# A token scatter in a mixture-of-experts layer: two scatters per dense step instead of three, from step 14, and a GpSimd drain behind the last

### What is the reference?

```python
x = x + xattn(layernorm(x), ctx, ...)          # attention, self and cross
h = layernorm(x).reshape(-1, 256)              # T = 2048 rows
logits = h @ router_w                          # 8 experts
top_logits, top_indices = jax.lax.top_k(logits, 2)
scores = jax.nn.softmax(top_logits, axis=-1)
flat_idx = top_indices.reshape(-1)
sorted_pos = jnp.argsort(flat_idx, stable=True)
permuted = h[sorted_pos // 2]                  # rows sorted by expert
for e in range(8):                             # 256 -> 2*512 -> 256
    g, u = jnp.split(permuted @ w1[e], 2, axis=-1)
    out = where(expert_ids == e, (silu(g) * u) @ w2[e], out)
combined = (unpermute(out).reshape(T, 2, 256) * scores[..., None]).sum(axis=1)
shared = silu(h @ w_gate) * (h @ w_up) @ w_down   # 256 -> 1024 -> 256
x = x + combined + shared
```

### What does the change do?

The wait ahead of scatter i (i = 0 to 31, over both slots) was for gu_done to reach i // 3 + 16, that is 16 to 26. It becomes i // 2 + 14, that is 14 to 29. Behind the wait for all 32 scatters, GpSimd runs one drain instruction.

```diff
                     for t in range(NT):
-                        pool.wait_ge(s["gu_done"], (NT * slot + t) // 3 + 16)
+                        pool.wait_ge(s["gu_done"], (NT * slot + t) // 2 + 14)
                         pool.indirect_dma_start(xbuf[:, :],
                                                 bass.IndirectOffsetOnAxis(ap=pos[:, slot, t:t + 1], axis=0),
                                                 xn[:, t, :].bitcast(U32), None).then_inc(s["scattered"], 16)
                 pool.wait_ge(s["scattered"], 16 * 2 * NT)
+                pool.drain()
                 pool.wait_ge(s["x_out"], 16 * NGT)
```

### What does the profiler show before the change?

How to read it: one execution, slowest core, us unless ns; L and a number is a source line. 1 busy time by engine, 2 the same in 40 slices (tenths; PEclk the granted TensorE clock), 3 DMA queues, 4 the chain that set the end, 5 groups by cost and what they waited for, 6 DMA issues and landing times.

```text
span 1015.1 us, 21692 instructions
## 1 busy us (share of the span) xinstructions
PE 948.4 (93%) x7240; PEld 675.8 (67%) x7240; DVE 797.5 (79%) x1706; ACT 736.3 (73%) x1364; POOL 451.4 (44%) x673
## 2 busy tenths in 40 slices
PE   5478999999999999999999999999998899999992
PEld 2366777777777777777777777766555566666661
DVE  7678999999999999999999999976995654444441
ACT  6868888888888888888888898853655455555551
POOL 5224565465465455555555555511066113333332
PEclk9789999999999999999999999999999899999997
DMA  9923301001001001001001001214367513433321
GB/s 267 248 71 77 63 28 43 27 27 43 27 28 43 27 27 43 27 28 43 27 28 42 27 27 44 89 52 163 109 204 228 193 33 48 74 49 52 44 32 21
DMA packets 37162, 70.35 MB, mean 69 GB/s; under 512 B 4032, under 2 KB 25152, under 8 KB 36928
## 3 DMA queue, kind: packets, MB, share of 16 engines
q1 hardware_dynamic: 27600, 54.39, 16.8%
q0 software_dynamic: 9456, 14.59, 8.5%
HBM read 55.52 MB, written 18.68 MB: 73 GB/s over the span
## 4 chain that ended last, share of the span: by engine, by line
PE 65%; DMA 15%; issue 6%; DVE 6%; ACT 4%; POOL 1%; POOLq 0%; SPq 0%; ACTq 0%; DVEq 0%
PE b_pj L329 22%; DMA out<-xn 13%; PE b_sc L355 10%; PE b_tr L345 8%; PE b_o L382 7%; PE b_acc L419 5%; PE b_pt L372 3%; PE b_pj L1321 2%; PE b_o L1366 2%; PE b_tr L1321 1%; DMA prob<-in_w_all 1%; PE b_sc L1321 1%; PE b_pj L1254 1%; DMA wload<-in_ffw 1%; DVE a L1640 1%
## 5 line engine op out<-in xcount | busy, mean ns | idle before, releaser
L664 POOL TENSOR_TENSOR root<-vareps,neghalf 128x4 f32<-128x4 f32 (+1 forms) x128 | 174.5, 1363 | 10.0
L657 POOL TENSOR_TENSOR var<-ssq,unit 128x4 f32<-128x4 f32 (+1 forms) x128 | 53.3, 416 | 252.2 <-DVE ssq L496 252.2
L329 PE MATMUL b_pj<-w_hi,xq 128*128 128x512 f16 x384 | 147.4, 384 | 1.8 <-DVE xq L647 1.5
L329 PE MATMUL b_pj<-w_lo,xq 128*128 128x512 f16 x384 | 146.6, 382 | 0.0
L430 ACT ACTIVATE sq<-b_pj 128x512 f32<-128x512 f32 x192 | 114.3, 596 | 43.5 <-PE b_pj L329 40.9
L496 DVE TENSOR_REDUCE ssq<-sq 128x4 f32<-128x512 f32 x192 | 130.1, 678 | 11.8 <-ACT sq L430 11.8
L507 DVE TENSOR_TENSOR nrm<-raw,rstd 128x512 f32<-128x512 f32 x192 | 128.2, 668 | 1.1 <-POOL rstd L668 0.8
L1230 POOL DMA_INDIRECT out<-xn x39 | 60.6, 1554 | 153.4 <-DMA out<-xn 104.7
L355 PEld LDWEIGHTS b_sc<-kT,qT 128*128 128x128 f32 x1024 | 122.0, 192 | 5.0 <-ACT qT L456 0.3
L355 PE MATMUL b_sc<-kT,qT 128*128 128x64 f32 x1024 | 122.3, 273 | 0.0
L345 PE MATMUL b_tr<-ident,nrm 128*128 128x128 f32 x768 | 116.6, 275 | 5.1 <-DVE nrm L507 4.9
(11 more groups left out here) (314 smaller groups left out, 2258.5 us busy)
## 6 DMA issues: line engine op xcount, KB each, us to landing
nst<-in_ffw SPq DMA_DIRECT2D x40, 512.0 KB, 3.7
wload<-in_ffw SPq DMA_DIRECT2D x20, 512.0 KB
xbuf<-zero SPq DMA_DIRECT2D x39, 129.0 KB, 2.8
xn<-xbuf SPq DMA_DIRECT2D x9, 516.0 KB, 4.1
x_sb<-in_x SPq DMA_DIRECT2D x4, 512.0 KB, 13.6
wproj<-in_ctxT SPq DMA_DIRECT2D x1, 2048.0 KB, 10.4
xhl<-in_w_all SPq DMA_DIRECT2D x4, 512.0 KB, 20.8
wproj<-in_wprojT POOLq DMA_DIRECT2D x4, 512.0 KB, 5.8
```

The source lines that it names most:

```text
L329: last = pe.matmul(o, x, w[kind][:, k, at:at + BANK], start=(k == 0 and n_ == 0), stop=(k == KT - 1 and n_ == len(terms) - 1))
L664: pool.tensor_tensor(root[:, r % 2, c, :], vareps[:, r % 2, c, :], neghalf[:, 0:1].unsqueeze(2).to_broadcast(shape), ALU.pow).then_inc(s[" ...
```

### What were the times without the change?

| | before |
|---|---|
| median of three runs | 1008.35 us (1007.67 to 1011.25) |
| the profiled execution's own time | 1016.82 us |
| its span in the profile | 1015.1 us, mean granted clock 0.982 |
| PE, DVE, ACT, POOL busy over the span | 93%, 79%, 73%, 44% |
| scatters (L1222) | 32, the median 963 ns, starting from 740.4 to 790.6 us |
| one dense step on PE where nothing disturbs it | 2.59 us gate and up, 1.31 us down |
| window 760 to 784 us | PE busy 24.00 us, DMA share 0.82, PEclk 1.00 |
| window 784 to 791 us | PE busy 0.54 us, DMA share 0.29, PEclk 0.75 |
| first gather transpose of the expert tiles on PE (L1241) | 813.2 us |
| result scatters (L1230) | 39, from 828.2 to 1004.0 us, landing 3.8 us after issue |

### What did the forecast say?

TensorE was taken to bound the dense steps. Removing the hole would win 8.4 us, about 1.5 come back, some 7 stay; without the hole, 0 to 3 us are lost. Weighed at under even odds: 1005.5 us, range 999.5 to 1011.

### Did it help?

The edit hardly moved the run time (-0.37%).

The kernel takes 1003.86 us, the median of 20 runs (1002.85 to 1008.16). The kernel before took 1007.76 us in 20 runs beside them (1006.84 to 1011.32). The medians are 3.90 us apart, which is 0.39%. The ratio given with the runs, which is not formed from the two medians, is 0.9963, with a 95% interval of 0.9953 to 0.9972. The profiled execution took 1003.78 us, with a span of 1002.0 us. The profile of before had a span of 1015.1 us, so the two profiles differ by 13.1 us and the medians of the timed runs by 3.9. Most of what the profiles show is thus not the effect of the change, and the reading has to find the 3.9 us in them.

A forecast was written before the change was run, and what follows sets the result against it.

The forecast's parts named there:

- the likeliest class: Whole kernel: time within 0.5% of before, chance 0.50, against 0.36 for faster and 0.14 for slower.
- costs nothing: GpSimd's new drain behind the scatters: falls into a stretch where GpSimd idles 36 us, at no cost.
- The wider spacing of the scatters: Dense steps: two scatters per 3.90 us; if this removes the hole, last projection ends at 803.6 us, some 7 us won.
- a hole of 6.46 us: TensorE in the dense steps, during slot 1's scatters: gap of 6.46 us, whole disturbance 8.4 us.
- the clock lost behind it: TensorE after the hole: down projection 2.74 instead of 1.31 us, gate part 1.84 instead of 1.30; 1.43 + 0.54 us.
- a burst of scatters every 1.27 us: Slot 1's scatters, back to back: read as holding up an engine and so making the 6.46 us hole.
- the 8.5 us between the profiled execution and the median: 1016.82 against 1008.35 us: about the hole's size, so most timed runs may not have it and nothing is won.
- nearly even odds: Hole in the timed runs: given a bit less than even odds, partly as smaller stalls.
- The smaller stalls: Timed runs: the form in which the hole might partly appear there; no size of their own.
- The later last scatter: End of the scatters: issued by 793 us, lands about 4 us later; without the hole the later gate costs 0 to 3 us.
- the wait for projection 29: Gate of the last scatter: ends 11.7 us before the last dense projection's end at 803.6, at 791.9 us.
- the 8.6 us of before: Load of the sorted rows: starts near 797.5 us, takes about 8.6, to 806; TensorE wants it at 804.8.

### Why the prediction came out near, and on the wrong reason

The forecast was 1005.5 us with a range of 999.5 to 1011, and the best chance on a change of under 0.5%. The time was 1003.86 us against 1007.76 us before (ratio 0.9963), so the range and the likeliest class held. The reasons behind them mostly did not. That the number came near is luck: the forecast lay 2.85 us below its 1008.35 us for a hole whose cost shows in no timed run, and the drain, to which it gave nothing, brought 3.6.

- **The main cause, which the prediction missed, is the drain.** It was said that the drain falls into a stretch where GpSimd idles, and "costs nothing". That is right for its cost: it ran for 3.99 us from 796.3 us on, and GpSimd's next work came at 819.4. But it was given no gain, and it has the whole gain. In each of these kernels GpSimd also runs a drain at the program's end, after everything else is done, and this one fell from 6.85 to 3.23 us. With the drain alone the kernel took 1004.22 us (ratio 0.9964), and with the new waits alone 1007.78 us (ratio 1.0009), against 1007.72 us before.
- **What the drain does for the end.** A GpSimd drain takes time nearly in proportion to the DMAs that GpSimd has issued since the last one. GpSimd issues 16 weight loads in the attention part, 32 scatters into the buffer and 39 result scatters. After the 16 loads a drain took 1.38 us, after the last 19 result scatters (with one more drain behind the 20th) 1.60, after 39 3.23, after the loads and the first 32 scatters (48) 3.99, after all scatters (71) 5.85, and after all 87, as at the end of the kernel before, 6.85 us. From (3.231 - 1.598) / 20 that is 0.082 us for each, plain or indirect. Time elapsed and other work do not set it: ahead of the drain of 1.38 us GpSimd had run for 737 us, with 600 instructions that the profile counts. Nor does the amount moved: the 16 loads are 5.24 MB in 2304 packets, the 39 result scatters 5.11 MB in 5616. Work that would stand at the end of the program, where nothing overlaps it, is thus moved into a stretch in which GpSimd waits for TensorE.
- **The wider spacing of the scatters.** It was forecast to remove a hole of 6.46 us on TensorE, with the clock lost behind it 8.4 us, if the hole exists in timed runs. The hole is in the one profile of the kernel before (an execution of 1016.82 us). It is in none of the five other profiles, three of which have the old spacing (the drain alone, the drain ahead of the scatters, the two drains). None of the 47 timed runs of the kernel before is over 1011.32 us. Another step that failed is the cause that was read into the hole: a burst of scatters every 1.27 us is not enough to make it. With the drain alone the old waits send them out as closely up to 782.73 us, with TensorE busy for all 7.00 us of the window 784 to 791 us. That the hole may be absent from timed runs was also said, from the 8.5 us between the profiled execution and the median, and this was right. The mistake was to give it nearly even odds all the same, and so to subtract part of it. The smaller stalls that the prediction also allowed for may exist: single runs lie some 3 to 4 us above the rest, 4 of 47 of the kernel before, 3 of 12 with the new waits alone, 4 of 20 with the full change. The new waits do not remove them. What they are was in no profile, and whether they come more often with the new waits is not settled.
- **The later last scatter.** It was forecast to cost 0 to 3 us, since the wait for projection 29 ends near 791.9 us. That wait ended as said (the last two scatters start at 791.87 and 793.14 us), but the load of the rows starts at 796.33 us and needs 5.3 us at the median, not the 8.6 us of before. In the run with the drain alone, which has the old waits and no hole, the load started at 795.73 us, so the later scatter cost the load 0.6 us. TensorE's last dense projection ends at 803.3 us, and its first transposes of the sorted rows start at 804.4 in both, with no wait for them. With the new waits alone the kernel took 1007.78 us against 1007.72 (interval of the ratio 0.9999 to 1.0019).
- **Where the profile held it.** The span of before is 1015.1 us, and GpSimd's last result scatter starts at 1004.03. Of these 11.1 us the scatter and its landing take 3.8. Most of the rest, some 7 us, is the drain of 6.85 us. It was in no row of the page, and the prediction has no term for it. After the change the distance is 1002.0 - 994.76 = 7.2 us.

The Trainium skill ("VectorE: DVE Perf Modes", section "The DRAIN you can't avoid") counts a second kind of drain besides the one behind each VectorE operation: boilerplate ahead of and behind a program, on all engines, of about 12 ns each. At the start of this program (L1775 in the profile of before) the drains agree with it on four engines, with 7 to 10 ns, and GpSimd's took 174 ns. At the program's end they do not: 123 ns on SyncE, 464 on VectorE, 665 on TensorE's queue, 504 on ScalarE and 6851 on GpSimd. The profile puts those down to a line of the kernel itself (L1064, the statement whose end closes the block of all engines), so they may be of another kind than the page's. For what can be saved there, the measured time decides.

What the drain works through inside GpSimd was not shown. The Trainium skill ("DMA: Bandwidth & Descriptors", section "SWDGE vs HWDGE vs iDMA") says that descriptors of GpSimd's DMAs are written by software on its own cores into rings that the DMA engines empty. No run here looks into those rings, so whether the drain's work has to do with them stays open.

### What carries over to other kernels?

Look at what lies between the last useful instruction and the end of the span. If GpSimd issues many DMAs, ask for the drain at the program's end by its line, and put a drain of your own where GpSimd has an idle stretch off the critical path that is longer than 0.08 us for each DMA issued since the last drain, and where its DMAs have landed. Don't put it between DMAs that follow closely on one another: a drain added behind the 20th of the 39 result scatters, which start some 4.6 us apart, held the next one up by 0.8 us. And when one profiled execution is far above all timed runs (1016.82 us against 1006.66 to 1011.32), settle with a second profile whether a hole in it belongs to the kernel.

### What did the hardware show beyond expectation?

- The cost of GpSimd's drain grows with the count of its DMAs and not with their size: 16 weight loads of 256 and 512 KB cost 1.38 us, and 39 result scatters 3.23 us, which is 0.086 and 0.083 us for each, though both groups move some 5.1 to 5.2 MB. GpSimd's drain at the program's start, with no DMA ahead of it, took 0.17 us. At the largest count it falls short of the line: after 87 DMAs it was 6.851 us, where 0.047 + 87 x 0.0817 gives 7.15. Why was not tried.
- A drain put right behind the 20th result scatter, with that DMA still under way, spanned 4.79 us, where the proportion for 20 DMAs gives 1.7. Its start in the trace (908.6 us) lies ahead of the scatter that it follows (908.83 us), so the span holds that scatter's issue of 1.55 us too. Result scatters land 3.8 us after issue, so that one was under way until about 912.6 us. Whether the drain waited for the landing is not shown.
- TensorE can stand still for 6.46 us in one execution (and VectorE for 9.12 us, ended by "remote") and not in five other profiled ones of nearly the same program. What it was stays open.
